# Edge attention on a graph: two of four streams of windowed sums moved from accumulating writes to load, add and store

### Which function is being tuned?

```python
Q = (x @ WQ).reshape(N, H, dh)
K = (x @ WK).reshape(N, H, dh)
V = (x @ WV).reshape(N, H, dh)
Eh = (edge_attr @ WE).reshape(-1, H, dh)
score = K[src] * Q[dst] * (1.0 / np.sqrt(dh)) * Eh
s = jnp.exp(jnp.clip(jnp.sum(score, axis=-1), -5.0, 5.0))
msg = V[src] * s[:, :, None]
wV = jax.ops.segment_sum(msg, dst, num_segments=N)
Z = jax.ops.segment_sum(s, dst, num_segments=N)
h_attn = (wV / (Z[:, :, None] + ATTN_EPS)).reshape(N, D)
```

### Which lines change?

Streams 0 and 1 of the attention (2 chunks of 7 for b = 0, 3 of 8 for b = 1) leave the accumulating DMAs. SyncE loads their bands of `attn_sums` into new buffers `bands`; VectorE adds the copied sums into those buffers one step after the sums; ScalarE stores them from there, two groups after the sums. Streams 2 and 3 stay with GpSimd. SyncE's order in a step becomes offsets, bands, windows, edges; the rounds of the summing matmuls become (3), (2), (0, 1). Loads of window bases skip their runtime bounds check everywhere, in the passes too.

```diff
-ATTEND_PLAN = Plan(picked=(0, 1, 2, 3), returned_parts=())
+ATTEND_PLAN = Plan(picked=(0, 1, 2, 3), returned_parts=(0,))
...
-        g.bases[0:1, bass.ds((i + b * g.PAIRS) * TILES + first, n)], [eng.engine], min_val=0, max_val=g.N - WINDOW)
+        g.bases[0:1, bass.ds((i + b * g.PAIRS) * TILES + first, n)], [eng.engine], min_val=0, max_val=g.N - WINDOW,
+        skip_runtime_bounds_check_because="setup clamps every base to 0 .. N - WINDOW")
...
-        rounds = ((3,), (0, 1), (2,))
-        round_at = (0, 3, 6)
+        rounds = ((3,), (2,), (0, 1))
...
+        bands = [sb(f"bands{b}", [P, CHUNKS - round_at(b, first_returned), AT]) for b in range(2)]
...
+            def windowed(sp):
+                def step(i, b, remain=2, with_bands=True):
+                    load_offsets(g, s, sp, 0, i, b, g.near_table, near_offsets, "target_rows_found")
+                    if with_bands:
+                        load_bands(g, s, sp, 0, *ahead(i, b, -4), g.attn_sums, band_of, plan)
                     load_windows(g, s, sp, 0, i, b, g.x1_table, windows, plan)
+                    load_edges(i, b, remain)
...
             def copy_window_sums(i, b):
 
-                wait_for_scatters(s, act, b, i)
+                wait_for_scatters(s, act, b, i, plan.accumulated)
+                act.wait_ge(s["bands_added"][b], i)
                 for r in range(3):
...
+            def return_sums(i, b):
+                bases = load_bases(g, act, i, b, plan.returned)
+                act.wait_ge(s["bands_added"][b], i + 1)
+                gate(g, act)
+                for j in plan.returned:
+                    table, rows_in = window_result_of(b, j)
+                    act.dma_start(window_of(table, bases[j], b, j), rows_in).then_inc(s["scattered"][b][j], 16)
...
                     if remain > 1:
                         copy_edges(*ahead(i, b, 2))
+                    if not first:
+                        return_sums(i - 1, b)
                     if remain > 0:
                         weigh(*ahead(i, b, 1), 3)
...
+                def add_bands(i, b):
+                    dve.wait_ge(s["result_ready"][b], i + 1)
+                    dve.wait_ge(s["bands_loaded"][b], (i + 1) * 16 * len(plan.returned))
+                    first, cols = round_at(b, first_returned), sum(SPANS[b][j] for j in plan.returned)
+                    sums = window_sums[b][:, first:first + cols, :].rearrange("p c f -> p (c f)")
+                    band = bands[b][:, 0:cols, :].rearrange("p c f -> p (c f)")
+                    dve.tensor_tensor(band, sums, band, ALU.add).then_inc(s["bands_added"][b], 1)
...
                         weigh_values(*ahead(i, b, 1))
+                    if not first:
+                        add_bands(*ahead(i, b, -1))
                     if remain > 1:
                         copy_picked(*ahead(i, b, 2))
```

More of the change, by code:

```diff
@@ L459, in _ @@
             dve.wait_ge(ends_converted, 1)
-            dve.tensor_scalar(base_rows[0:G, :], edge_rows_f[0:G, 1, 0:GROUP:P], float(g.N - WINDOW), None,
-                              ALU.min).then_inc(bases_ready, 1)
+            dve.tensor_scalar(base_rows[0:G, :], edge_rows_f[0:G, 1, 0:GROUP:P], float(g.N - WINDOW), 0.0,
+                              ALU.min, ALU.max).then_inc(bases_ready, 1)
             dve.wait_ge(bases_ready, 1)
@@ L869, in gather_and_add_windows, with load_bands @@
         wait_for_scatters(s, pool, b, n_pairs + runs)
-def load_bands(g, s, sp, runs, i, b, table, bands, plan):
+def load_bands(g, s, sp, runs, i, b, table, band_of, plan):
     bases = load_bases(g, sp, i, b, plan.returned)
@@ L878, in load_bands @@
         gate(g, sp)
-        sp.dma_start(bands[b][:, chunks_in_sums(b, j), :].rearrange("p c f -> p (c f)"), window_of(table, bases[j], b, j)
-                     ).then_inc(s["bands_loaded"][b], 16)
+        sp.dma_start(band_of(b, j), window_of(table, bases[j], b, j)).then_inc(s["bands_loaded"][b], 16)
 def return_bands(g, s, act, runs, i, b, bases, window, plan):
@@ L1011, in pass_messages, with band_of @@
         bands = [sb(f"bands{b}", [P, plan.band_chunks, D]) for b in range(2)]
+        def band_of(b, j):
+            return bands[b][:, chunks_in_sums(b, j), :].rearrange("p c f -> p (c f)")
         def window_result_of(b, j):
@@ L1052, in step @@
                     if with_bands:
-                        load_bands(g, s, sp, runs, *ahead(i, b, -2), g.sums[k % 2], bands, plan)
+                        load_bands(g, s, sp, runs, *ahead(i, b, -2), g.sums[k % 2], band_of, plan)
                     load_offsets(g, s, sp, runs, i, b, g.near_table, near_offsets, "target_rows_found")
@@ L1062, in windowed @@
                 for b in range(2):
-                    load_bands(g, s, sp, runs, PAIRS - 1, b, g.sums[k % 2], bands, plan)
+                    load_bands(g, s, sp, runs, PAIRS - 1, b, g.sums[k % 2], band_of, plan)
             in_its_form(g, sp, general, windowed)
@@ L1566, in attend @@
         near_offsets = [sb(f"near_offsets{b}", [P, GROUP], I16) for b in range(2)]
-        windows = [sb(f"windows{b}", [P, CHUNKS, D]) for b in range(2)]
-        target_row = [sb(f"target_row{b}", [P, CHUNKS, P]) for b in range(2)]
+        windows = [sb(f"windows{b}", [P, max(plan.pick_chunks, TILES), D]) for b in range(2)]
+        target_row = [sb(f"target_row{b}", [P, max(plan.pick_chunks, TILES), P]) for b in range(2)]
+        fetched = [sb(f"fetched{b}", [P, len(plan.fetched), D]) if plan.fetched else None for b in range(2)]
         spread = [sb(f"spread{b}", [P, CHUNKS, P]) for b in range(2)]
@@ L1574, in attend, with chunks_in_round, round_at @@
         result = [window_sums[b][:, 0:TILES, :] for b in range(2)]
-        rounds = ((3,), (0, 1), (2,))
-        round_at = (0, 3, 6)
+        rounds = ((3,), (2,), (0, 1))
+        first_returned = min(r for r, streams in enumerate(rounds) if streams[0] in plan.returned)
+        def chunks_in_round(b, r):
+            return sum(SPANS[b][j] for j in rounds[r])
+        def round_at(b, r):
+            return sum(chunks_in_round(b, q) for q in range(r))
         def place_of(b, j):
@@ L1583, in place_of, with sums_at, band_of, window_result_of @@
             return r, at
+        def sums_at(b, j):
+            r, at = place_of(b, j)
+            return round_at(b, r) + at
+        bands = [sb(f"bands{b}", [P, CHUNKS - round_at(b, first_returned), AT]) for b in range(2)]
+        def band_of(b, j):
+            at = sums_at(b, j) - round_at(b, first_returned)
+            return bands[b][:, at:at + SPANS[b][j], :].rearrange("p c f -> p (c f)")
+        def window_result_of(b, j):
+            at = sums_at(b, j)
+            if j in plan.returned:
+                return g.attn_sums, band_of(b, j)
+            return g.attn_sums, window_sums[b][:, at:at + SPANS[b][j], :].rearrange("p c f -> p (c f)")
         ps_turn = ps("ps_turn")
@@ L1596, in end, with ends_of @@
                 return gathered[b][e][:, j, :], g.x1_table[:, :], numbers[b][:, at:at + 1]
+            def ends_of(b, j):
+                source, target = end(b, j, 0), end(b, j, 1)
+                if j not in plan.fetched:
+                    return [source]
+                return [source, (fetched[b][:, plan.fetched.index(j), :], *target[1:])]
             def result_of(b, j):
                 return g.attn_sums[:, :], targets_to[b][:, j:j + 1], result[b][:, j, :]
[L1601 to L1604, removed]
             in_its_form(
@@ L1610, in _ @@
                 lambda eng: gather_and_add_windows(
-                    g, s, eng, 0, lambda b, j: [end(b, j, e) for e in range(1 + (j in plan.fetched))],
-                    window_result_of, PAIRS, plan))
+                    g, s, eng, 0, ends_of, window_result_of, PAIRS, plan))
         @block.sync
@@ L1632, in load_edges @@
                                  ).then_inc(s["edges_loaded"][b], 16)
-            def load(i, b, windowed, remain=2):
-                if windowed:
-                    load_windows(g, s, sp, 0, i, b, g.x1_table, windows, plan)
[L1637 to L1646, removed]
-                for remain in (1, 0):
-                    load(PAIRS - 1 - remain, 0, windowed, remain)
-                    load(PAIRS - 1 - remain, 1, windowed, remain)
-            in_its_form(g, sp, lambda _: over_pairs(False), lambda _: over_pairs(True))
+            def general(sp):
+                def step(i, b, remain=2):
+                    load_edges(i, b, remain)
+                    load_offsets(g, s, sp, 0, i, b, g.offset_table, offsets, "same_ready")
+                for i in loop(sp, 0, PAIRS - 2):
+                    step(i, 0)
+                    step(i, 1)
+                for remain in (1, 0):
+                    step(PAIRS - 1 - remain, 0, remain)
+                    step(PAIRS - 1 - remain, 1, remain)
@@ new lines, in windowed @@
+            def windowed(sp):
[3 more added lines that the diff above has]
```

(44 more changed lines are left out.)

### What does the profiler show before the change?

How to read it: one execution, slowest core, us unless ns; L and a number is a source line. 1 busy time by engine, 2 the same in 40 slices (tenths; PEclk the granted TensorE clock), 3 DMA queues, 4 the chain that set the end, 5 groups by cost and what they waited for, 6 DMA issues and landing times. The chain is left out here.

```text
span 4892.7 us, 113795 instructions
## 1 busy us (share of the span) xinstructions
PE 4195.9 (86%) x26286; PEld 3300.4 (67%) x26286; DVE 3017.2 (62%) x8045; ACT 1461.3 (30%) x3054; POOL 2651.1 (54%) x2995
## 2 busy tenths in 40 slices
PE   7799999987999999879999994049999997589953
PEld 6677777776777777767777773048888886544433
DVE  4366666643666666436666666866666666856588
ACT  2211111122111111221111114754444443333367
POOL 1376777713777767127777662148888885000034
PEclk9999999999999999999999997579999999989955
DMA  7788787877777777786777776879999997720358
GB/s 261 242 242 240 240 241 240 241 264 254 208 206 207 206 206 207 237 272 203 206 206 206 206 206 194 287 213 189 188 183 188 182 188 157 245 95 0 116 207 290
DMA packets 826420, 1023.57 MB, mean 209 GB/s; under 512 B 117191, under 2 KB 696838, under 8 KB 826342
## 3 DMA queue, kind: packets, MB, share of 16 engines
q1 hardware_dynamic: 474470, 512.91, 34.5%
q0 software_dynamic: 165040, 336.74, 27.5%
q10 hardware_dynamic: 186832, 173.00, 10.5%
HBM read 654.02 MB, written 368.18 MB: 209 GB/s over the span
## 5 line engine op out<-in xcount | busy, mean ns | idle before, releaser
L768 POOL DMA_INDIRECT gathered_m<-sums,numbers_m x1176 | 1117.2, 950 | 466.5 <-issue 366.5
L1203 ACT ACTIVATE hidden_m<-ps_hidden_m,bm_col 128x512 f32<-128x512 f32 x294 | 202.0, 687 | 1793.8 <-PE ps_hidden_m L1087 1793.8
L768 POOL DMA_INDIRECT gathered_m<-in_x_dram,numbers_m x588 | 559.0, 951 | 239.7 <-issue 189.1
L1097 PE MATMUL ps_msg_m<-Wm2n_sb,hidden_m 128*128 128x128 f32 x4704 | 573.4, 275 | 0.2 <-issue 0.2
L1083 PE MATMUL ps_hidden_m<-turned_m,Wm_sb 128*128 128x512 f32 x1176 | 556.9, 596 | 0.0
L1087 PE MATMUL ps_hidden_m<-turned_m,Wm_sb 128*128 128x512 f32 x1176 | 552.6, 592 | 0.0
L1097 PEld LDWEIGHTS ps_msg_m<-Wm2n_sb,hidden_m 128*128 128x128 f32 x4704 | 548.9, 192 | 0.4 <-issue 0.4
L1159 PE MATMUL ps_sum_m<-messages_m,spread_m 128*128 128x128 f32 x4410 | 540.8, 275 | 2.4 <-DVE messages_m L1287 2.4
L1297 DVE TENSOR_TENSOR window_sums_m<-ps_sum_m,bands_m 128x256 f32<-128x256 f32 (+1 forms) x882 | 405.8, 488 | 192.0 <-PE ps_sum_m L1159 174.7
L1159 PEld LDWEIGHTS ps_sum_m<-messages_m,spread_m 128*128 128x128 f32 x4410 | 515.8, 192 | 4.4 <-DVE messages_m L1287 2.9
L768 POOL DMA_INDIRECT gathered_t<-x_table,numbers_t x392 | 390.0, 995 | 129.7 <-issue 113.9
(11 more groups left out here) (189 smaller groups left out, 7425.8 us busy)
## 6 DMA issues: line engine op xcount, KB each, us to landing
bands_m<-sums SPq DMA_DIRECT2D x441, 128.0 KB
bands_m<-sums SPq DMA_DIRECT2D x294, 192.0 KB
sums<-window_sums_m ACTq DMA_DIRECT2D x294, 192.0 KB
sums<-window_sums_m ACTq DMA_DIRECT2D x441, 128.0 KB, 2.4
sums_in_u<-sums SPq DMA_DIRECT2D x98, 512.0 KB
sums<-new_sums_u POOLq DMA_DIRECT2D x98, 512.0 KB, 4.6
near_offsets_m<-near_table SPq DMA_DIRECT2D x294, 128.0 KB
bands_m<-sums SPq DMA_DIRECT2D x441, 64.0 KB
```

The costliest lines, as they stand in the source:

```text
L768: pool.indirect_dma_start(out=into, out_offset=None, in_=table, in_offset=bass.IndirectOffsetOnAxis(ap=index, axis=0)).then_inc(s["gathere ...
L1097: mm = pe.matmul(ps_msg[:, j * D:(j + 1) * D], hidden[m][:, j * P:(j + 1) * P], g.Wm2n_sb[:, m, :], start=(m == 0), stop=(m == 1))
L1203: act.activation(hidden[0][:, :], ps_hidden[0][:, :], ACT.Relu, bias=g.bm1_col[:, 0:1]).then_inc(s["hidden_ready"][0], 1)
```

### How long did it take before?

| what | value |
|---|---|
| time, median of 3 | 4893.36 us |
| the profiled execution: its own time / span of its trace | 4894.78 us / 4892.7 us |
| 400 us of attention (3500 to 3900 us): busy PE, DVE, ACT, POOL | 368.25, 276.24, 172.13, 345.66 us |
| granted TensorE clock / mean share of the 16 DMA engines there | 1.00 / 0.92 |
| another 400 us of attention (3300 to 3700): groups begun | 45 |
| 400 us of a message pass (1500 to 1900): queue q0, gathers only | 19.38 MB, 19.0% |
| the same stretch: queue q10, ScalarE's plain stores | 24.35 MB, 18.3% |

### What was predicted before the run?

The prediction took GpSimd's queue to bound each attention group, with PE setting the pace after the change. Its terms summed as 4893 - 48 (PE's wait) + 5 (the last groups' added work) = 4850 us, range 4828 to 4894.

### Faster or slower?

New time over old: 0.9885, so faster.

| | before | after |
|---|---|---|
| time, median | 4892.33 us (4 runs) | 4837.47 us (4 runs, 4829.66 to 4841.34) |
| span of the profiled execution | 4892.7 us | 4836.5 us |
| ratio after / before | | 0.9885, 95% interval 0.9871 to 0.9899 |
| us a group in attention (below) | 8.93 | 8.35 |
| first bulk load of the stage after attention | 4131.8 us | 4072.3 us |

The change saves 55 us. The message passes keep their time: PE is busy for 400.00 of 400 us from 1500 to 1900 us in both traces, and the attention's first gather starts at 3231.3 us before and 3229.7 us after. The time a group takes is read from ScalarE's copy of the turned edges, which runs once a group: 98 copies start from 3239.2 to 4105.2 us before, 866.0/97 = 8.93 us, and from 3237.0 to 4046.8 us after, 809.8/97 = 8.35 us. The difference, 0.58 us, times 97 is 56 us: it is the whole gain.

A forecast was written before the change was run, and what follows sets the result against it.

The forecast's parts named there:

- GpSimd sets the pace: In attention, GpSimd's four gathers and four accumulating issues make 8.76 us of the 8.8 us a group takes.
- Then PE sets the pace, and only its wait for gathered rows is won, 0.5 us a group, 48 us: In attention, GpSimd falls to 6.9 us; PE's 0.59 us wait less a remnant is won over 97 groups.
- The last groups' load, add and store add 5 us: In the attention's last groups, the returned streams' load, add and store add about 5 us once.
- VectorE's add, about 0.5 us, has room: In each attention group, VectorE's add over 272 or 408 columns fits, as VectorE is busy 6.1 us of 8.8.
- ScalarE's stores stand where it waits anyway, the excess delays the exponential by some tenths: In attention, two stores fall in ScalarE's 1.05 us a group wait for clipped scores; any excess delays the exponential by tenths.
- No wait on the bands: In attention, the bands load two groups ahead of their use, so no wait on them was expected.
- The DMA engines are the main doubt: In attention, 0.3 us of 8.2 us engine time a group is saved; engines some 95% busy may land transfers later.
- The skipped bounds checks are worth 0 us: In the message passes, the skipped checks sit on queues that bound nothing: 0 us.
- The way to a slower kernel: In attention, ScalarE's issues and the add lengthen a loop by 1.3 us to 8.9 us: 4915 us; slower, chance 0.13.

### Why was the prediction right?

The main cause: before the change GpSimd's instruction queue set the pace of the attention, and two accumulating DMA issues less per group, of 0.94 us each, unblocked it. With two issues put back, as 4 KB accumulations into a scratch tensor, the changed kernel took 4904.03 us, the kernel before 4903.06 us in the same round: the whole gain was gone. With the issues kept and about a third of the accumulated bytes removed from the kernel before, the time didn't move (ratio 0.9995, 0.9985 to 1.0004). The forecast was 4850 us; measured were 4837.47 us. The 13 us between them are 8 us of gain that was underestimated (56 us, not 48) and a cost of 5 us at the end of the attention that didn't appear.

Step by step:

- "GpSimd sets the pace": right. Four gathers at 0.94 + 0.30 us and four accumulating issues at 3.80 us come to 8.76 us of the 8.93 us that a group took. The gathers averaged 0.995 us, not 0.94, and busy time and issue gaps fill the whole stretch of 400 us. (The prediction rounds 400/45 = 8.89 us down to 8.8.) A memset that occupies GpSimd for 0.42 us, added to the kernel before, made each group 0.37 us longer and the kernel 33 us slower, though it moves no data by DMA.
- "Then PE sets the pace, and only its wait for gathered rows is won, 0.5 us a group, 48 us": the mechanism was right, the size too small. A group became 0.58 us shorter, 56 us over 97 groups, and PE is then busy for 96% of the time. That 0.58 us nearly equals the wait of 0.59 us is partly chance. The wait for gathered rows went entirely, but 14.2/48 = 0.30 us a group of waiting for the window sums came in its place, which leaves 0.29 us. The rest lies in PE's matmul rows, whose ends are modelled: over the whole attention PE's idle time fell by 35 us and its busy time from 801.0 to 780.1 us, with the same 5985 matmuls. The weight-load rows account for more: their idle time there fell from 119.4 to 69.4 us, 50 of the 56 us. In 400 us, 33.4/45 = 0.74 us a group ahead of the gathered rows went, and ahead of the window sums 0.25 us a group became 0.51.
- "The last groups' load, add and store add 5 us": wrong, 0 us. From the last copy of turned edges to the first load of the next stage it took 26.6 us before and 25.5 us after; the load, add and store came in the place of two accumulations. Without the load, add and store it was 23.9 us.
- "VectorE's add, about 0.5 us, has room": right. It takes 0.528 us (median); VectorE's busy time rose from 277.86 to 310.74 us in 400, and from 3300 to 3700 us no wait of PE for the copy behind it is listed.
- "ScalarE's stores stand where it waits anyway, the excess delays the exponential by some tenths": right, but the sum holds no price for it, and there is one. VectorE's wait for the exponential grew from 0.38 to 0.91 us a group, and PE's wait for the window sums from nearly nothing to 0.30 us. Without the load, add and store a group takes 8.22 us in place of 8.35, so some 12 us of the possible gain are paid for the added work. That ScalarE's store issues are the reason is read from their place ahead of the exponential and the copies; no run isolates them. Part of PE's new wait comes without them: with all streams accumulated but the new order of the sums kept, it was 4.4 us in 400.
- "No wait on the bands": nearly right. VectorE waited for them three times in the whole attention, 8.3 us in all, none of it from 3300 to 3700 us. SyncE does wait for the earlier stores before it loads the bands, 83.0 us in 400, without a cost that shows: its later loads have two groups of room.
- "The DMA engines are the main doubt": they didn't bind. With an eighth less of their busy time on the accumulating queue, and the mean share down from 0.93 to 0.85, the kernel before kept its time. After the change their share stayed at 0.92 with groups 0.58 us shorter. The engines' time per group fell from 0.93 x 8.93 = 8.3 us to 0.92 x 8.35 = 7.7 us, 0.6 us in place of the 0.3 us forecast, and the share was 92%, not 95%; that a lower load buys nothing by itself is what the run with fewer bytes shows. The Trainium skill, "DMA: Bandwidth & Descriptors", rules for kernel authors, says that spreading DMAs over issuing engines gives no bandwidth and saves only sequencer issue time. On the issue time the traces agree: the 1.9 us a group taken off GpSimd paid, and the 0.6 us of engine time did not.
- "The skipped bounds checks are worth 0 us": right. With SyncE's order, the rounds and the skipped checks alone, all streams still accumulated, the kernel had 1.0010 (1.0000 to 1.0019) of its time before.
- The way to a slower kernel, a loop over VectorE and ScalarE of 8.9 us a group, had its two ingredients (the delayed exponential, the add), but VectorE still waits for PE and ScalarE ahead of its first multiplication, 38.4 us in 48 groups, where it waited 72.7 us in 45. It has 0.80 us a group left of 1.62. The group before took 8.93 us and not 8.8, so a loop of 8.9 us alone would not have made the kernel slower.

### What carries over to other kernels?

Add up an engine's queue per group, issues of DMAs and the gaps between them included, before reading the DMA share: here a DMA share of 0.93 bound nothing, and a GpSimd queue shown as 86% busy, with the gaps between its issues as idle time, set the pace. Once the binding queue is relieved, the gain is bounded by what the next engine has to spare, not by what was removed (0.58 us of 1.9 us). Work moved to another engine should stand behind what that engine does for the critical one; here the added load, add and store gave back 0.12 us a group, most likely through the two store issues ahead of ScalarE's exponential and copies.

### What did the runs show of the hardware that wasn't expected?

- What an accumulating DMA costs GpSimd didn't follow its size. With streams 0 and 1 of the kernel before cut to 4 KB each, the four issues took 3.76 us in a group of the timeline, and 3.80 us with all their bytes; the 177 issues in 400 us took 167.0 us, 0.94 each, and 168.5 us for 178 before.
- On the DMA engines such a cut saves less than its bytes suggest. It took 7.3 MB of 35.00 MB from queue q0, a fifth, and 7.6 points of its 60.1% share, an eighth, at nearly the same number of packets (31411 and 31317).
- The same transfers occupied the engines for different times. With SyncE's new order, the new rounds and the skipped checks alone, all streams still accumulated, q1 moved 39.13 MB at 34.3% (3.5 us per MB), before the change 39.57 MB at 32.5% (3.3 us per MB). With the bands gone from the changed kernel it was 43.20 MB at 38.0% (3.5). The kernel before with a fifth fewer bytes on q0 stayed at 3.3 (39.71 MB, 32.5%). So the step goes with these edits and not with the load; which of them makes it is open. The share of busy time isn't a fixed price per byte.
